# Attention and recurrent layer on eight cores: slots reordered, and the second batch's values worked out in the head

### Which function is being tuned?

```python
def attn(x, Wq, Wk, Wv, Wo, bo):           # x: 8 x 4096 x 1024, 16 heads of 64
    q = (x @ Wq.T).reshape(N, S, H, hd).transpose(0, 2, 1, 3)
    ...
    att = softmax(einsum('nqhd,nkhd->nhqk', q, k) / sqrt(hd), axis=3)
    out = einsum('nhqk,nkhd->nqhd', att, v).reshape(N, S, D)
    return out @ Wo.T + bo
...
    def step(c, xt):                        # 8 steps over the first axis in this layout
        ft = sigmoid(xt @ wf.T + c @ uf.T + bf)
        it = sigmoid(xt @ wi.T + c @ ui.T + bi)
        gt = tanh(xt @ wc.T + c @ uc.T + bc)
        return ft * c + it * gt
    h = tanh(x @ wo.T + c_final @ uo.T + bo)
...
x = x + layernorm(attn(layernorm(x)))
x = x + layernorm(ffn(layernorm(x)))
```

### What does the change do?

- The head works out V of batches 0 and 1, in the order batch 0 half 0, batch 1 half 0, batch 0 half 1, batch 1 half 1; all eight tiles of x are normalised and flipped first, one flip ahead of each group, and all eight V tiles are stored before the first V loads.
- Block 0 then has one K or Q group a slot; in blocks 1 to 5 each quarter has two V groups and four K or four Q groups, in turn; Z comes after the first group of a slot.
- Statistics are split in two halves over two slots, the apply comes a slot later, the flip and its copy also. The output eviction of the values moves to odd slots.
- The early post tiles: exl has memory of its own, ez is loaded in slot 6 of eight before, exr in slot 1 with a semaphore of its own that GpSimd's addition waits for, the statistics are split over slots 1, 3, 6 and 7, and the apply is in the next slot 0. The SyncE queue is reordered to match.

```diff
-    return ([("V", 0, i % 4, i // 4) for i in range(8)]
+    return ([("V", i // 4 % 2, i % 4, i // 8) for i in range(16)]
...
+def fill(n, i):
+
+    if n == NB - 1:
+        return ("F", 0, i // 3, i % 3)
+    if n == NB - 2:
+        if i < 8:
+            return ("V", n + 1, i // 2, i % 2)
+        return ("K" if i < 16 else "Q", n + 1, i % 4, i // 4 % 2)
+    tt, j = i // 6, i % 6
+    if j < 2:
+        return ("V", n + 1, tt, j)
+    return ("KQ"[tt % 2], n + 1, j - 2, tt // 2)
...
+    if n == 0:
+        out = [("KQ"[zt % 2], 1, zh, zt // 2)]
     else:
-        first = (s // 4) * 6 + (0, 1, 2, 4)[zh]
-        for i in range(first, first + (1 if zh < 2 else 2)):
-            out.append(("F", 0, i // 3, i % 3))
+        first = zt * 6 + (0, 1, 2, 4)[zh]
+        out = [fill(n, i) for i in range(first, first + (1 if zh < 2 else 2))]
+    if zh < 2 and (zt >= 2 or n > 0):
+        out.append(("Z", n - 1, 2 + zt, zh) if zt < 2 else ("Z", n, zt - 2, zh))
...
-    exl = at("exl", [128, D], BF16, oXR)
+    exl = at("exl", [128, D], BF16, oEXL)
...
+            if i < 7:
+                flip1(i + 1)
             group(key)
-            if i in (12, 14, 17, 19):
-                flip1(4 + (12, 14, 17, 19).index(i))
...
-            if n < 6 and s % 4 == 2:
+            if n < 6 and s % 4 == 3:
...
+                v.wait_ge(d_ez, 16 * (u + 1))
...
-            if G < NG and n < 6:
-                u = (n + 2) * 4 + s // 4
+            if n < 6:
+                u = G // 4 + 8
                 if s % 4 == 0:
-                    stats1(u)
+                    stats1a(u)
                 elif s % 4 == 1:
+                    stats1b(u)
+                elif s % 4 == 2:
                     apply1(u)
-                elif s % 4 == 3:
-                    flip1_out(u)
-            if 32 <= G < 96:
+            if 32 <= G <= 96:
                 e = (G - 32) // 8
-                if G % 8 == 3:
-                    post_stats(e)
+                if G % 8 == 0 and e > 0:
+                    post_apply(e - 1)
+                elif G % 8 == 1:
+                    post_stats_a(e)
+                elif G % 8 == 3:
+                    post_stats_b(e)
                 elif G % 8 == 6:
-                    post_stats2(e)
+                    post_stats2_a(e)
                 elif G % 8 == 7:
-                    post_apply(e)
+                    post_stats2_b(e)
...
+            if 5 <= G < 112 and G % 2 == 1:
+                oevict((G - 5) // 2)
+            elif G >= 112 and G % 2 == 0:
                 oevict((G - 4) // 2)
...
+                    g.wait_ge(d_exr, 16 * (e + 1))
...
-        def early_load(u):
+        def early_z_load(u):
             s.wait_ge(d_zs[u % 2], 16 * (u // 2 + 1))
             if u >= 1:
-                s.wait_ge(d_exl, 16 * u)
+                s.wait_ge(p_x1, u)
+            s.dma_start(out=ez[:], in_=z_scr[u]).then_inc(d_ez, 16)
+
+        def early_xr_load(u):
+            if u >= 1:
                 s.wait_ge(d_ex1, 16 * u)
-            s.dma_start(out=ez[:], in_=z_scr[u]).then_inc(d_el, 16)
-            s.dma_start(out=exr[:], in_=xr_d[u]).then_inc(d_el, 16)
+                s.wait_ge(p_ap, u)
+            s.dma_start(out=exr[:], in_=xr_d[u]).then_inc(d_exr, 16)
...
+            if 30 <= G <= 97:
+                e = (G - 32) // 8
+                if G % 8 == 6:
+                    if e >= 0:
+                        early_x1_store(e)
+                    if e < 7:
+                        early_z_load(e + 1)
+                elif G % 8 == 1:
+                    if e > 0:
+                        early_xl_store(e - 1)
+                    if e < 8:
+                        early_xr_load(e)
...
+            if n < 6 and sl % 4 == 2 and G // 4 + 10 < 32:
+                xload(G // 4 + 10)
```

More of the change, by code:

```diff
@@ L33, in slot_groups @@
     n, s = G // 16, G % 16
-    out = []
     zt, zh = s // 4, s % 4
[L36 to L42, removed]
-        first = (s // 4) * 6 + (0, 1, 2, 4)[zh]
-        for i in range(first, first + (1 if zh < 2 else 2)):
[L45 to L50, removed]
-    else:
-        first = (s // 4) * 6 + (0, 1, 2, 4)[zh]
-        for i in range(first, first + (1 if zh < 2 else 2)):
-            out.append(("F", 0, i // 3, i % 3))
+    if n == 0:
+        out = [("KQ"[zt % 2], 1, zh, zt // 2)]
+    else:
+        first = zt * 6 + (0, 1, 2, 4)[zh]
+        out = [fill(n, i) for i in range(first, first + (1 if zh < 2 else 2))]
+    if zh < 2 and (zt >= 2 or n > 0):
+        out.append(("Z", n - 1, 2 + zt, zh) if zt < 2 else ("Z", n, zt - 2, zh))
     if n == 6 and s in MV_SLOTS:
@@ L141, in build @@
     oXR = region(8192)
-    oM = region(2048)
+    oM = region(1728)
+    oEXL = region(2048)
     wq, wk, wv, wo = (at(n, [128, 8192], BF16, o) for n, o in
@@ L153, in build @@
     vst = [at(f"vst{i}", [128, 16, 128], BF16, oVT + 4096 + 4096 * i) for i in range(3)]
-    vhead = [at(f"vhead{i}", [128, D], BF16, oP + 2048 * i) for i in range(4)]
+    vhead = [at(f"vhead{i}", [128, D], BF16, (oP, oXR)[i // 4] + 2048 * (i % 4))
+             for i in range(8)]
     xhead = [xin[0], xin[1], zb[0], zb[1]]
@@ L173, in misc @@
         mo[0] += (n + 31) // 32 * 32
-        assert mo[0] <= oM + 2048
+        assert mo[0] <= oM + 1728
         return at(name, shape, dt, o)
@@ L183, in build @@
     mhalf = misc("mhalf", [128, 2], F32)
-    hmv = [misc(f"hmv{i}", [128, 4], F32) for i in range(3)]
-    hrs = [misc(f"hrs{i}", [128, 2], F32) for i in range(3)]
-    hnm = [misc(f"hnm{i}", [128, 2], F32) for i in range(3)]
     junk = misc("junk", [128, 1], F32)
@@ L193, in build @@
     rs_ = [misc(f"rstd{i}", [128, 1], F32) for i in range(2)]
+    oHM = mo[0]
     bst1 = [misc(f"bst1_{i}", [128, 12], F32) for i in range(2)]
@@ L200, in build @@
     rs2 = [misc(f"rstd2_{i}", [128, 1], F32) for i in range(2)]
+    hmv, hrs, hnm = ([at(f"{nm_}{i}", [128, w], F32, oHM + 96 * j + 32 * i) for i in range(3)]
+                     for j, (nm_, w) in enumerate((("hmv", 4), ("hrs", 2), ("hnm", 2))))
     fwt = [at(n, [128, 8192], BF16, o) for n, o in
@@ L242, in build @@
     d_zs = [sem(f"d_zs{i}") for i in range(2)]
-    d_el, d_ex1, d_exl, d_xl = sem("d_el"), sem("d_ex1"), sem("d_exl"), [sem(f"d_xl{i}") for i in range(2)]
+    d_ez, d_exr, d_ex1, d_exl, d_xl = sem("d_ez"), sem("d_exr"), sem("d_ex1"), sem("d_exl"), [sem(f"d_xl{i}") for i in range(2)]
     d_us = [sem(f"d_us{i}") for i in range(3)]
@@ L332, in scores @@
             n = G // 16
-            if G % 16 == 0:
-                t.wait_ge(e_act, ACT_CNT[BN[("Q", n, 3, 1)]])
-                t.wait_ge(e_dve, DVE_CNT[BN[("Q", n, 3, 1)]])
+            if G % 8 == 0:
+                t.wait_ge(e_act, ACT_CNT[BN[("Q", n, 3, G % 16 // 8)]])
+                t.wait_ge(e_dve, DVE_CNT[BN[("Q", n, 3, G % 16 // 8)]])
             if G == 0:
@@ L393, in flip2 @@
             mm.then_inc(p_t2, 1)
-        for u in range(4):
-            flip1(u)
+        flip1(0)
         for i, key in enumerate(head_groups()):
+            if i < 7:
+                flip1(i + 1)
             group(key)
-            if i in (12, 14, 17, 19):
-                flip1(4 + (12, 14, 17, 19).index(i))
         def w_part(n, k):
@@ L510, in vector, with stats1a @@
     def vector(v):
-        def stats1(u):
+        def stats1a(u):
             r = u % 2
@@ L518, in stats1, with stats1b @@
             v.bn_stats(bst[r][:, 0:6], xi[:, 0:512])
+        def stats1b(u):
+            r = u % 2
+            xi = xhead[u % 4] if u < 8 else xin[r]
             v.bn_stats(bst[r][:, 6:12], xi[:, 512:1024]).then_inc(s_bs, 1)
@@ L521, in stats1 @@
             v.bn_aggr(mv[r][:], bst[r][:]).then_inc(s_bn, 1)
+        def stats1(u):
+            stats1a(u)
+            stats1b(u)
         def apply1(u):
@@ L584, in ptrans, with post_stats_a @@
             v.transpose(pt[G % 2][:], pn[G % 2][:]).then_inc(s_tr, 1)
-        def post_stats(u):
+        def post_stats_a(u):
             r = u % 2
@@ L589, in post_stats @@
             if u < 8:
-                v.wait_ge(d_el, 32 * (u + 1))
+                v.wait_ge(d_ez, 16 * (u + 1))
             else:
@@ L593, in post_stats, with post_stats_b @@
             v.bn_stats(bst1[r][:, 0:6], z[:, 0:512])
+        def post_stats_b(u):
+            r = u % 2
+            z = ez if u < 8 else zb[r]
             v.bn_stats(bst1[r][:, 6:12], z[:, 512:1024]).then_inc(p_bs1, 1)
@@ L596, in post_stats @@
             v.bn_aggr(mv1[r][:], bst1[r][:]).then_inc(p_bn1, 1)
+        def post_stats(u):
+            post_stats_a(u)
+            post_stats_b(u)
         def post_x1(u):
@@ L601, in post_x1, with post_stats2_a @@
             v.tensor_tensor(xrb[r][:], xrb[r][:], zb[r][:], AL.add).then_inc(p_x1, 1)
-        def post_stats2(u):
+        def post_stats2_a(u):
             r = u % 2
@@ L607, in post_stats2, with post_stats2_b @@
             v.bn_stats(bst2[r][:, 0:6], x1[:, 0:512])
+        def post_stats2_b(u):
+            r = u % 2
```

(90 more changed lines are left out.)

### Where does the old version spend its time?

How to read it: one execution, slowest core, us unless ns; L and a number is a source line. 1 busy time by engine, 2 the same in 40 slices (tenths; PEclk the granted TensorE clock), 3 DMA queues, 4 the chain that set the end, 5 groups by cost and what they waited for, 6 DMA issues and landing times.

```text
span 1439.2 us, 25930 instructions; the slowest of 8 cores (1426.5 to 1439.2 us)
## 1 busy us (share of the span) xinstructions
PE 1318.3 (92%) x8256; PEld 739.5 (51%) x8256; DVE 823.0 (57%) x1447; ACT 562.3 (39%) x1570; POOL 423.3 (29%) x887
## 2 busy tenths in 40 slices
PE   3878998978798898999999999999999999999993
PEld 1646675755556475765444444444444444444441
DVE  3446785877768686567454554545445453226774
ACT  1226664555555555456322222222222222213664
POOL 4014443554444454233110010101101010002887
PEclk9989999999999999999999999999999999999997
DMA  9975777666676674872742222222222112019784
GB/s 195 167 121 124 140 137 159 154 120 178 147 183 138 157 177 126 289 268 82 259 137 88 88 88 74 88 84 93 103 86 91 45 59 73 1 29 336 265 291 190
DMA packets 126372, 202.52 MB, mean 141 GB/s; under 512 B 72704, under 2 KB 78848, under 8 KB 123136
## 3 DMA queue, kind: packets, MB, share of 16 engines
q1 hardware_dynamic: 110256, 175.71, 39.3%
q0 software_dynamic: 15984, 25.17, 13.1%
HBM read 158.91 MB, written 83.89 MB: 169 GB/s over the span
## 4 chain that ended last, share of the span: by engine, by line
PE 68%; DMA 15%; DVE 6%; issue 3%; POOL 3%; SPq 3%; ACT 1%; POOLq 0%; DVEq 0%; ACTq 0%
PE ps_s L413 10%; PE ps_s L425 10%; PE ps_big L425 10%; PE ps_big L413 10%; PE ps_big L300 6%; DMA exr<-xr 6%; PE ps_big L326 4%; PE ps_big L288 3%; PE ps_big L309 3%; PE ps_s L484 3%; PE ps_o L484 2%; DMA wv<-wvT 2%; DMA xl_scr<-exl 2%; PE ps_big L484 2%; SPq L1010 2%
## 5 line engine op out<-in xcount | busy, mean ns | idle before, releaser
L906 POOL TENSOR_SCALAR pn<-p,rl 128x128 bf16<-128x128 f32 x512 | 181.8, 371 | 353.2 <-DVE rl L573 352.7
L808 ACT ACTIVATE p<-ps_s,nm 128x128 f32<-128x128 f32 x512 | 181.5, 368 | 230.1 <-DVE nm L577 225.7
L288 PE MATMUL ps_big<-wv,xT 128*128 128x512 bf16 x512 | 133.2, 409 | 26.7 <-DVE zb L559 13.6
L300 PE MATMUL ps_big<-xT,wq 128*128 128x256 bf16 x1024 | 127.2, 280 | 17.2 <-DVE zb L559 14.2
L300 PE MATMUL ps_big<-xT,wk 128*128 128x256 bf16 x1024 | 123.4, 275 | 1.5 <-DMA wk<-wkT 0.7
L645 DVE SCALAR_TENSOR_TENSOR ti<-ti,tg 128x512 f32<-128x512 f32 x64 | 44.2, 690 | 140.6 <-ACT tg L857 140.6
L326 PE MATMUL ps_big<-wo,zT 128*128 128x512 bf16 x512 | 121.8, 382 | 0.8 <-ACT zT L819 0.8
L300 PEld LDWEIGHTS ps_big<-xT,wq 128*128 128x128 bf16 x1024 | 99.9, 100 | 31.6 <-issue 18.7
L300 PEld LDWEIGHTS ps_big<-xT,wk 128*128 128x128 bf16 x1024 | 98.7, 99 | 13.3 <-issue 1.9
L808 ACT ACTIVATION_READ_ACCUMULATOR p<-ps_s,nm 128x1 f32 x512 | 104.9, 205 | 0.0
L577 DVE TENSOR_REDUCE nm<-ps_s 128x4 f32<-128x512 f32 x128 | 87.8, 686 | 28.7 <-PE ps_s L345 27.4
(11 more groups left out here) (154 smaller groups left out, 2429.2 us busy)
## 6 DMA issues: line engine op xcount, KB each, us to landing
z_scr<-zb SPq DMA_DIRECT2D x32, 512.0 KB, 7.3
h<-x_scr SPq DMA_DIRECT2D x32, 512.0 KB, 6.6
out<-h SPq DMA_DIRECT2D x32, 512.0 KB, 3.5
xin<-x SPq DMA_DIRECT2D x28, 512.0 KB, 6.8
zb<-z_scr SPq DMA_DIRECT2D x24, 512.0 KB, 4.3
xrb<-xr SPq DMA_DIRECT2D x24, 512.0 KB, 3.5
x_scr<-xrb SPq DMA_DIRECT2D x24, 512.0 KB, 2.9
vst<-v_scr SPq DMA_DIRECT2D x64, 128.0 KB, 8.2
```

Source lines behind the costliest of these rows:

```text
L288: mm = t.matmul(bank[:], xT[n % 2][:, ft * 512 + i * 128:ft * 512 + (i + 1) * 128], wv[:, ft * D + half * 512:ft * D + half * 512 + 512], ...
L300: mm = t.matmul(bank[:, e * 256:(e + 1) * 256], w[:, ft * D + c * 128:ft * D + (c + 1) * 128], xT[n % 2][:, ft * 512 + half * 256:ft * 512 ...
L808: ex = a.activation(p32[G % 2][:, c], psS[G % 2][:, c], AF.Exp, bias=nm[G % 2][:, pk:pk + 1], accum_out=ls[G % 2][:, pk:pk + 1])
L906: op = g.tensor_scalar(pn[G % 2][:, c], p32[G % 2][:, c], rl[G % 2][:, pk:pk + 1], 1.0, AL.mult, AL.mult)
```

### What were the times without the change?

| what | before |
|---|---|
| time, median of 3 runs | 1448.91 us (1448.73 to 1460.34) |
| profiled execution: its time / its span (slowest core) | 1440.71 / 1439.2 us |
| spans of the 8 cores | 1426.5 to 1439.2 us |
| TensorE (PE) busy | 1318.3 us, 92% |
| VectorE (DVE) busy | 823.0 us, 57% |
| ScalarE (ACT) busy | 562.3 us, 39% |
| GpSimd (POOL) busy | 423.3 us, 29% |
| chain that ended last, by engine | PE 68%, DMA 15%, DVE 6%, issue 3%, POOL 3%, SyncE queue 3% |
| of it, DMA exr<-xr / xl_scr<-exl / wv<-wvT | 6% / 2% / 2% |

### What happened to the run time?

Run time went down by 4.8%.

| what | after |
|---|---|
| time, median of 4 runs | 1382.4 us (1379.23 to 1516.03; before: 1448.82, 4 runs) |
| ratio to the kernel before | 0.9516, 95% interval 0.9454 to 0.9577 |
| profiled execution: its time / its span | 1384.04 / 1382.5 us (core 6) |
| spans of the 8 cores | 1367.0 to 1382.5 us |

Without it the median is 1380.8 us. The kernel is faster by 4.2 to 5.5%, some 66 to 70 us. The two profiled executions differ by 56.7 us (1440.71 and 1384.04); that the timed runs of before are 8 us above its profiled one is not explained by these traces.

A forecast was written before the change was run, and what follows sets the result against it. The prediction took TensorE to bound the kernel where the change acts, whenever nothing stalls it. Its terms summed as 1448.9 - 44 (blocks 2 to 5) - 4 (head) = 1401 us, in 1380 to 1432.

The forecast's parts named there:

- The cause named: Blocks 2 to 5: 64 us over four blocks at 65.0, mostly the chain's wait for exr before VectorE's statistics, taken off.
- I give it 5 us a block, 20 us in all: Blocks 2 to 5: VectorE, busy 40.24 of 50 us, has little slack, taking 20 us off the gain, leaving 44.
- Head and block 0, forecast at 4 us: Eight values groups fill the 5.5 us wv wait; block 0 lighter, first p's 8.3 us wait can stay; 4 us gained.
- The strongest way to slower: exr lands after the fifth slot, blocking GpSimd; old stalls return, fuller head adds 15 us: about 1464 us; slower 0.05.
- The sum: Whole kernel: 44 us from blocks 2 to 5 and 4 us from the head off 1448.9, giving 1401 us.

### Why was the prediction right in its direction and too small?

**The cause named was the right one, and the way it is mended was half seen.** The prediction said that the 64 us by which blocks 2 to 5 exceeded four stall-free blocks were VectorE's wait for the exr load, and that the earlier ez load, exl's own memory and the later need of exr take it off. In the trace before, VectorE waited 42.8 to 50.8 us per core, in eight waits, one for each early post tile, for the loads of ez and exr; exr took 10.9 us in the median to land on core 0. In the trace after it waits at most 8.8 us, and blocks 2 to 5 fall from 319.2 to 259.4 us in the median of the cores: that is all of the gain, since the median core's whole span fell by 59.6 us (1434.7 to 1375.1). With the new early post tiles alone, put into the kernel before, these blocks took 285.1 us. What the prediction did not see is that the reordered SyncE queue removes the same wait: with the early loads put ahead of the v and z stores and of the next x load, and nothing else changed, they took 282.5 us. exr was then issued 3.6 us sooner within its group of eight slots (at 5.4 us in place of 9.0) and landed 7.0 us after its issue in place of 10.9, medians over the eight cores. In the kernel before, SyncE first waited for VectorE's apply to issue the x load, and seven of the eight early loads stood behind it and the z store, four of them also behind a v store: 1 or 1.25 MB in all.

By the Trainium skill, "DMA: Bandwidth & Descriptors", section "Queues, rings and completion order", SyncE's transfers share one row of rings, and each DMA engine takes descriptors in ring order. The runs agree as far as they reach: the same 512 KB load lands in 7.0 and not 10.9 us once it is ahead of the others.

**The step that failed: "I give it 5 us a block, 20 us in all".** The prediction took 20 us off the gain for VectorE's lack of slack, since it was busy 40 of 50 us. Measured, seven of eight cores lose nothing like it: on core 0 blocks 2 to 5 take 259.2 us, 64.8 each, with VectorE busy 225.17 us of them (87%) and TensorE 259.05 us. The slowest core, 6, loses 8 us, and that is no lack of slack either: its VectorE still waits 8.8 us for ez. So the term of 20 us, off the gain of these blocks, measured 0 to 2 us on seven cores: the whole excess of these blocks came off, 60 us in the median core and not 44. Here a second engine that was busy 87% of the time cost the first nothing by itself. The other runs show that this slack was not free: with loads and queue mended and the old order of work on the engines, the blocks stayed at 275.7 us, 16 us above the change. TensorE's waits there were 8.6 us for VectorE's applies and 5.3 us for ScalarE's evictions on core 0, and 6.0 and 8.5 us on core 7. The new order of the groups gives 5 us of these, the finer placing of statistics, applies, flips and evictions some 9 us. So 20 us were near the loss of the old order, though VectorE, named for all of it, accounts for about half, and the change removed that loss as well; alone, the group order made these blocks slower, 332.7 us, since the load was still waited for.

**Head and block 0, forecast at 4 us.** It was said that eight values groups fill the wait for the weights wv and that block 0 is lighter, with the wait for the first p left. The wait for wv stayed (6.1 us, 5.5 before), and so did that for the first p (5.6 us, 8.3 before). In the profiled pair the stage up to block 1 is 6.0 us shorter, but with the old head put back the kernel took 1376.5 us against 1380.8, with ratios whose intervals overlap (0.942 to 0.952 and 0.945 to 0.958), and block 2 began at 216.4 us in the median of the cores and not at 221.3: the head is worth nothing that can be seen. That block 2 began 4.1 us sooner in the change than in the kernel before (225.4 us) is near the forecast 4 us, but by luck. The lighter block 0 leaves TensorE idle behind a load of x, on core 0 with a mean granted clock of 0.81 over 27 us, and takes 63.5 us where the heavier one takes 57.7.

The Trainium skill, "TensorE: Matmul & The Clock Gate", part 1, says that activity releases the throttle and idleness brings it back. The trace agrees: blocks 2 to 5 went from a mean granted clock of 0.96 with 49 us of idle (324.20 - 274.96) to 1.00 with 0.2 us on core 0. The last section has a stretch in which the clock was low without any idleness.

**The strongest way to slower** had the exr load block GpSimd at the addition. It does so for 0.6 us once on core 6, and on no other core.

**The sum.** Forecast 44 + 4 = 48 us off; measured 66 by the medians of all four runs, 68 without the one of 1516.03 us, and 70 by the ratio (0.9516 x 1448.8 = 1378.7). In the profiled pair 56.3 us are shown, all in blocks 2 to 5; the 10 to 14 us beyond are in the timed runs and can't be placed. The range of 1380 to 1432 us was cut too high for the same reason as the sum: its lower end left 69 us of gain, for a change that gave 66 to 70.

### What carries over to other kernels?

When an in-order engine waits for a load, look first at what the issuing queue holds in front of that load, transfers and semaphore waits alike: moving the load forward in the queue gave as much here (37 us) as a buffer of its own and an earlier request (34 us); together they gave 44. Two parts of a change can mend the same wait, and then either alone shows most of the gain and neither is its price. Only with the wait gone did the new order of the matmul groups pay, 5 us; tried alone it cost 13 us.

### What did the runs show of the hardware?

A pair of cores can run at a lower clock with TensorE fully busy and the other cores of the die at full clock: in one execution, of the kernel before with both loads mended and the group order, cores 4 and 5 took 72 us for block 1, at a granted 0.89, while core 3 took 65.0 us at 1.00. Forty microseconds of it, core 4 and then core 7:

```profile
170.00:210.00 40.00, 40.00 (x283) 26.75 (x281) 26.78 (x50) 22.03 (x84) 15.38 (x41) 0.83 0.51 112
```

```profile
170.00:210.00 40.00, 40.00 (x322) 27.19 (x320) 31.76 (x58) 26.11 (x103) 17.89 (x48) 1.00 0.67 129
```

TensorE was not idle, so the mean of 0.83 was not brought about by a wait in this stretch; what did it can't be told from these traces. From 110 to 200 us the mean on core 4 is 0.81 with TensorE busy for all 90 us. Each of the five executions of this kernel had at least one pair of cores at 0.961 to 0.965 over the span; the executions of the change that the ratio counts had none. A single 512 KB load also had no fixed price: exr landed in 5.0 to 14.8 us on core 0 of the kernel before.
